# A four-layer graph network on one core: a last stage as one pipeline, seven slots in the node network, and padding rows written beside a pass

## The chip, the core and the metric

One core of a Trainium2 chip runs the whole program. The core has TensorE (PE: matrix products and turns of tiles, into 8 PSUM banks), VectorE (DVE), ScalarE (ACT), GpSimd (POOL, here the issuer of gathers and scatters by index), SyncE (SP, here the issuer of ordinary DMAs), and 16 DMA engines between its SBUF and the memory. The metric is the device time of one execution in microseconds; lower is better.

## What is computed

A residual network of four graph layers over 6,250 nodes of 128 numbers and 106,250 directed edges, sorted by dst (`_L0` to `_L3` below are cut to their sums):

```python
edge_index = jnp.stack([src, dst])
h = jnp.maximum(_layernorm(x), 0.0)
x = x + _L0_gnn_ref(h, edge_index, edge_attr_128, ...)   # sums of neighbours, small network
h = jnp.maximum(_layernorm(x), 0.0)
x = x + _L1_gnn_ref(h, edge_index, edge_weight1, ...)    # two attention layers, 4 heads, batch norm
h = jnp.maximum(_layernorm(x), 0.0)
x = x + _L2_gnn_ref(edge_index, h, edge_attr_128, ...)   # attention by src and by dst, node network
h = jnp.maximum(_layernorm(x), 0.0)
x = x + _L3_gnn_ref(h, edge_index, ...)

# _L3, whose end the change rewrites (row = src, col = dst)
e = relu((h[row] - h[col]) @ e_w1 + e_b1) @ e_w2 + e_b2
agg = segment_sum(e, row, num_segments=6250)
out = relu(concatenate([h, agg], axis=1) @ n_w1 + n_b1) @ n_w2 + n_b2

# _L2, its node network: three wide layers, u is one row per graph of nodes
x = concatenate([node_feat, sent, recv, glob], axis=1)
h = relu(layer_norm(x @ mw0 + mb0)); h = relu(layer_norm(h @ mw1 + mb1)); out = h @ mw2 + mb2
```

## The kernel before

The program is a row of stages (class `Phase`). In each stage every engine has its own program, written out by hand; the engines wait for each other by semaphores. A stage ends with a barrier of all engines, so it takes as long as its slowest engine. The helper `in_step(count, (lag, f), ...)` (L162) writes an engine's program: for step n it calls each `f` with n - lag, in the order in which they are given.

**Nodes** lie in NT = 49 tiles of 128 (the last holds 106); NTG = 56 with padding. `BUNCH` groups the 49 tiles by four: 13 bunches, the last of one tile.

**Edges** are ordered by node tile twice: by dst (`rows_by_dst`) and by src (`rows_by_src`). Each order has SLOTS = 118,784 rows, in 232 groups of 4 tiles of 128, of which 106,250 are edges. The other 12,534 are padding, which must be zeros with a -1 in the record's first place; PADS = 98 scatters of 128 rows write them. A row of `rows_by_src` has 260 numbers (1,040 bytes), and its last four are the record: node in the tile, the other node, weight, zero.

**Late rows.** The first stage makes each edge's row and scatters it into `rows_by_dst`; it stores what `rows_by_src` needs in the order of the edges. Class `LateRows` (L663) scatters this into `rows_by_src` later, on POOL, beside other stages: a chunk is one load and five scatters of 128 rows, and there are 166. `LATE` (L1545) says how many chunks go beside which stage: 66 beside `edges`, 7 beside `comb`, 24 beside `enter`, 40 and 29 beside the two `mix` stages. Beside the last of them, `mix1`, POOL goes on with the padding (L712 to L717), from a tile of zeros.

**The passes of layer 2** (`attend_pass`, L1100) follow, first by dst (`recv`), then by src (`sent`). For each group: SP loads the rows of the edges (`rows`, ring of 7), the stored one-hots (`hot`, ring of 6; in the pass by dst only) and the nodes' own rows (`own`, ring of 4); POOL gathers the other node's row for each edge (`gat`, ring of 4, four gathers a group); PE spreads own rows, sums and maxima by one-hot products; VectorE adds (`sum_z`, then `join_edge`), weighs and keeps states; SP stores states. VectorE's step n works on group n for `join_edge`, n - 1 for `sum_z`, n - 4 for `weigh`. SP's step n has `load_rows(n)`, which waits for `weighed` of group n - 7, then `load_hot(n-1)`, `load_own(n-1)` and `store_state(n-8)`. POOL's gathers of group g wait for `joined` and `summed_z` of group g - 4.

The pass by dst also reads the records of the other order (`rec_s`: 128 x 928 pieces of 16 bytes, 1.86 MB), because the pass by src needs them: SP issues that load at the pass's start (L1448), and VectorE takes the indices out of it at the end (L1318).

**The node network** (`layer_2_mlp`, L2487) runs over tiles one by one with S = 6 slots of loads and stores. `over_groups` wants a multiple of the slots, so it handles TILE_COUNT = 54 tiles, of which 49 hold nodes.

**Layer 3** (`layer_3`, L2806) makes a table, runs a pass by src that leaves each node's sums and degree in `acc` (in SBUF), and then has three node passes (`node_pass`, L1548), one after the other, each over 14 groups of four tiles: `l3_agg_` (sums times e_w2, plus degree times e_b2), `l3_inner` (h and agg times n_w1, plus bias, relu), `l3_out` (times n_w2, plus bias, plus x). Each stores its result to memory for the next. A last stage copies the result to the output. The trace drops digits from names: `l_agg_`, `l_inner`, `l_out` are these passes, `l_attend_recv` is the pass by dst of layer 2, `l_sum` the pass of layer 3.

## Time and profile before

| | us |
|---|---|
| median of 3 runs (lowest, highest) | 12619.32 (12613.41, 12624.43) |
| profiled execution | 12607.39 |
| its span | 12605.4 |
| stage `mix1` (with POOL's padding at its end) | 6325 to 6700 |
| layer-2 pass by dst | 6716 to 8377 |
| node network | 10112 to 10916 |
| three node passes and copy to the output | 12245 to 12605 |

Engine names in rows are PE (product), PEld (its weight load), DVE, ACT, POOL, SP; "SPq" or "POOLq" is the engine's queue issuing a DMA. `L1502` is line 1502 of the kernel before. `out<-in` are the program's names. `[79.73 <-DMA ...]` is the engine's idle time before the instruction, and what ended it. The granted clock is PE's, as a share of 2.4 GHz: 0.50 is 1.2 GHz.

### The profile page before, as it was taken

Reading aid. Unit: us, or ns where it says so; the run is one execution under the profiler, and the core shown is the slowest. Engines: PE = TensorE matmul, PEld = TensorE weight load, DVE = VectorE, ACT = ScalarE, POOL = GpSimd, SP = SyncE. Lnnn points to the kernel's source line nnn. Section 1 sums busy time; section 2 is a strip of 40 time slices with the busy share of each in tenths; the row PEclk is TensorE's granted clock in tenths of the full one; section 3 lists DMA queues with packets and bytes.
Section 4 is the critical chain, followed back from the end, with each engine's and each line's share of the span. In section 5 each row is a group of like instructions: output and inputs, shape, how many; then the busy total and the mean of one; then the engine's idle time right before and its main releaser. Section 6 shows DMA issues by size and latency. Waiting matters only on the chain. (4 is left out here: it accounts for less than half of the span.)

```text
span 12605.4 us, 197256 instructions
## 1 busy us (share of the span) xinstructions
PE 7955.9 (63%) x55829; PEld 5863.7 (47%) x55829; DVE 8117.0 (64%) x24665; ACT 4645.9 (37%) x11986; POOL 7740.6 (61%) x7609
## 2 busy tenths in 40 slices
PE   2666564444677734777622666646666589777777
PEld 1444454443455522555412555534454444455555
DVE  9720452222899966999864999969999857522220
ACT  1343112221466631766501333424444323233320
POOL 5777677776777757777575666646666400077750
PEclk7788785555899977999966888879999889789885
DMA  5999993336877767777768888877666611122232
GB/s 167 302 309 309 292 282 101 105 104 127 246 212 212 211 154 223 214 213 213 169 223 157 255 256 255 255 167 200 199 201 199 158 48 29 41 52 52 52 47 86
DMA packets 1997775, 2236.94 MB, mean 177 GB/s; under 512 B 331915, under 2 KB 1627296, under 8 KB 1996635
## 3 DMA queue, kind: packets, MB, share of 16 engines
q1 hardware_dynamic: 1631195, 1189.67, 32.4%
q0 software_dynamic: 365504, 1034.65, 30.6%
q8 instruction: 465, 7.62, 0.3%
q14 instruction: 611, 5.01, 0.1%
HBM read 1529.77 MB, written 696.92 MB: 177 GB/s over the span
## 5 line engine op out<-in xcount | busy, mean ns | idle before, releaser
L1502 POOL DMA_INDIRECT l_attend_rows<-pair_table,idx_d x1856 | 1943.6, 1047 | 630.4 <-issue 560.0
L746 POOL DMA_INDIRECT l_sum_gat<-l_hw,idx_s x928 | 908.4, 979 | 1298.2 <-DVEq L929 1012.6
L878 DVE TENSOR_TENSOR acc<-acc,bank 128x129 f32 x1392 | 404.0, 290 | 2005.2 <-PE bank L865 1800.8
L1502 POOL DMA_INDIRECT l_attend_sent_gat<-latent_table,idx_s x928 | 981.4, 1057 | 733.7 <-DVE l_attend_sent_prod L1210 390.6
L1502 POOL DMA_INDIRECT l_attend_recv_gat<-latent_table,idx_d x928 | 991.3, 1068 | 605.7 <-DVE l_attend_recv_prod L1210 355.2
L1417 ACT CAST l_attend_lines<-bank 128x512 bf16<-128x512 f32 x1856 | 1030.5, 580 | 167.6 <-PE bank L1364 93.6
L746 POOL DMA_INDIRECT l_neigh_x<-y,idx_d x928 | 885.3, 954 | 303.0 <-issue 281.6
L639 POOL DMA_INDIRECT rows_by_dst<-edges_row,edges_pos_d x830 | 827.4, 997 | 266.8 <-issue 245.0
L1361 PE MATMUL bank<-ident_bf,l_attend_hot 128*128 128x512 bf16 x1856 | 719.3, 388 | 380.3 <-ACT l_attend_lines L1417 379.5
L865 PE MATMUL bank<-l_neigh_x,l_neigh_oh 128*128 128x129 f32 x1856 | 477.8, 438 | 619.3 <-issue 606.3
L865 PEld LDWEIGHTS bank<-l_neigh_x,l_neigh_oh 128*128 128x128 f32 x1856 | 415.6, 329 | 674.2 <-issue 674.2
L1364 PE MATMUL bank<-ident_bf,l_attend_line_bf 128*128 128x128 bf16 x7424 | 723.5, 220 | 0.0
L1383 PE MATMUL bank<-l_attend_w,l_attend_oh 128*128 128x136 f32 x3712 | 550.7, 292 | 242.2 <-ACT l_attend_oh L1404 215.1
L1364 PEld LDWEIGHTS bank<-ident_bf,l_attend_line_bf 128*128 128x128 bf16 x7424 | 574.7, 98 | 225.1 <-issue 9.1
L1383 PE MATMUL bank<-l_attend_recv_w,l_attend_recv_oh 128*128 128x130 f32 x1856 | 320.7, 326 | 463.8 <-DVE l_attend_recv_w L1283 357.2
L1383 PEld LDWEIGHTS bank<-l_attend_w,l_attend_oh 128*128 128x128 f32 x3712 | 471.2, 193 | 305.5 <-ACT l_attend_oh L1404 268.4
L464 PE MATMUL bank<-edges_w_edge,edges_attr_t 128*128 128x256 f32 x1660 | 545.4, 491 | 51.2 <-ACT edges_attr_t L486 43.4
L1348 PE MATMUL bank<-l_attend_own,l_attend_hot 128*128 128x132 bf16 x5568 | 411.3, 224 | 161.9 <-DMA l_attend_own<-own_pair 120.3
L1383 PEld LDWEIGHTS bank<-l_attend_recv_w,l_attend_recv_oh 128*128 128x128 f32 x1856 | 275.5, 227 | 496.0 <-issue 496.0
L689 POOL DMA_INDIRECT rows_by_src<-mix_late_row,pos_s x345 | 414.8, 1202 | 115.2 <-issue 104.1
L464 PEld LDWEIGHTS bank<-edges_w_edge,edges_attr_t 128*128 128x128 f32 x1660 | 396.9, 249 | 170.8 <-ACT edges_attr_t L486 100.3
L962 PE MATMUL bank<-l_sum_gat,neg_ident 128*128 128x512 f32 x464 | 294.3, 719 | 283.0 <-DMA l_sum_gat<-l_hw,idx_s 259.3
(496 smaller groups left out, 23636.4 us busy)
## 6 DMA issues: line engine op xcount, KB each, us to landing
l_attend_hot<-one_hots_by_dst SPq DMA_DIRECT2D x464, 256.0 KB
l_attend_recv_rows<-rows_by_dst SPq DMA_DIRECT2D x232, 512.0 KB
l_attend_sent_rows<-rows_by_src SPq DMA_DIRECT2D x232, 512.0 KB
rows_by_edge<-edges_row SPq DMA_DIRECT2D x166, 650.0 KB
l_attend_own<-own_pair SPq DMA_DIRECT2D x928, 99.0 KB
states<-l_attend_state SPq DMA_DIRECT2D x464, 136.0 KB
l_edges_x<-rows_by_dst SPq DMA_DIRECT2D x232, 264.0 KB
one_hots_by_dst<-l_neigh_hot SPq DMA_DIRECT2D x232, 256.0 KB, 2.4
```

The costliest lines, as they stand in the source:

```text
L464: last = nc.tensor.matmul(b[:, (c % 2) * 2 * D:(c % 2 + 1) * 2 * D], attr_t[half][:, c, :], w_edge[:, :], start=True, stop=True)
L639: pool.indirect_dma_start(out=kit.rows_d[:, :], out_offset=bass.IndirectOffsetOnAxis(ap=index, axis=0), in_=src, in_offset=None, **(dict(b ...
L689: pool.indirect_dma_start(out=kit.rows_s[:, :], out_offset=bass.IndirectOffsetOnAxis(ap=index, axis=0), in_=src, in_offset=None, **(dict(b ...
L746: pool.indirect_dma_start(out=self.gat[u][:, c, 0:self.width], out_offset=None, in_=self.table, in_offset=bass.IndirectOffsetOnAxis(ap=sel ...
L865: last = kit.nc.tensor.matmul(bank[:, at:at + width], oh[:, c, :], x[:, c, :], start=c % K == 0, stop=c % K == K - 1)
L878: kit.nc.vector.tensor_tensor(into, into, kit.bank[g.u][:, k * width:(k + 1) * width], ALU.add).then_inc(added[g.u], 1)
L1348: last = nc.tensor.matmul(into, hot[g % HOT][:, 1, c, :], own[g % OWN][:, c // K, k, :], start=layer == 1 and k == 0, stop=k == 2 and (lay ...
L1361: nc.tensor.matmul(bank[:, k * H * P:(k + 1) * H * P], hot[g % HOT][:, 0, c, :], kit.ident4_bf[:, 0:H, :], start=True, stop=False)
L1364: last = nc.tensor.matmul(bank[:, at:at + P], line_bf[g % 3][:, c, h:h + 1].broadcast_to([P, P]), kit.ident4_bf[:, 0, :], start=False, sto ...
L1383: last = nc.tensor.matmul(SUMS[:, at:at + W], oh[g % OH][:, c, :], w[g % 2][:, c, :], start=c % K == 0, stop=c % K == K - 1)
L1417: nc.scalar.copy(lines[g % 2][:, q * PER:(q + 1) * PER, :], MAX_BANK[n % 2][:, :].rearrange("p (c e) -> p c e", c=PER)).then_inc(copied, 1)
L1502: pool.indirect_dma_start(out=into[g % n][:, c, :], out_offset=None, in_=table, in_offset=bass.IndirectOffsetOnAxis(ap=index[:, g * G + c: ...
```

## The change

It has five parts.

*Padding.* The 98 padding scatters and their tile of zeros leave `LateRows`. A class `LatePads` has them, and the layer-2 pass by dst runs it: POOL fills the row at the pass's start, and after the four gathers of each of the groups 4 to 101 it issues one padding scatter.

*Records.* SP issues the load of the records no longer at the start, but in the step with `store_state(110)`, behind a wait for all padding scatters.

*Chunks.* `enter` gets 23 chunks in place of 24, the `mix` stages 36 and 34 in place of 40 and 29.

*Node network.* S = 7, so TILE_COUNT = 49; what alternated by slot now alternates by tile number.

*End.* The three node passes and the copy become one stage, `l3_end` (`finish_layer_3`). It first makes w_sums = e_w2 @ n_w1[128:] and b_sums = e_b2 @ n_w1[128:], so that the sums in `acc` go straight into the inner layer. Each bunch goes through four steps on PE (`turn` h and the sums; `multiply`; `turn_inner`; `multiply_inner`), and the result, added to x, goes to the output directly.

```diff
@@ class LateRows
             if last == CHUNKS_IN:
                 pool.dma_start(rest[:, :], kit.rest_by_edge[:, :]).then_inc(rest_in, 16)
-                pool.memset(zero[:, :], 0.0).then_inc(zeroed, 1)
-                pool.wait_ge(zeroed, 1)
-                pool.memset(zero[:, SROW - REC:SROW - REC + 1], -1.0).then_inc(zeroed, 1)
-                pool.wait_ge(zeroed, 2)
-                for c in range(PADS):
-                    scatter(pool, zero[:, :], kit.pads_s[:, c:c + 1], pads_gone, skip=True)
                 pool.wait_ge(rest_in, 16)
+class LatePads:
...
+    def begin(self, pool):
+        pool.memset(self.row[:, :], 0.0).then_inc(self.zeroed, 1)
+        pool.wait_ge(self.zeroed, 1)
+        pool.memset(self.row[:, SROW - REC:SROW - REC + 1], -1.0).then_inc(self.zeroed, 1)
+        pool.wait_ge(self.zeroed, 2)
+
+    def scatter(self, pool, c):
+        pool.indirect_dma_start(
+            out=self.kit.rows_s[:, :], out_offset=bass.IndirectOffsetOnAxis(ap=self.kit.pads_s[:, c:c + 1], axis=0), in_=self.row[:, :], in_offset=None,
+            bounds_check=SLOTS - 1, oob_is_err=False).then_inc(self.gone, 16)
@@ attend_pass, SP
-            if records:
-                sp.dma_start(kit.rec_s[:, :, :], kit.rows_s[:, SROW - REC:SROW].rearrange("(c p) f -> p c f", p=P)).then_inc(recs_in, 16)
+
+            def load_records(g):
+                if records and g == RECORDS_AT:
+                    sp.wait_ge(pads.gone, PADS * 16)
+                    sp.dma_start(kit.rec_s[:, :, :], kit.rows_s[:, SROW - REC:SROW].rearrange("(c p) f -> p c f", p=P)).then_inc(recs_in, 16)
...
-                in_step(GROUPS, (0, load_rows), *((lag + 1, f) for lag, f in loads), (1, load_own), (8, store_state))
+                in_step(GROUPS, (0, load_rows), *((lag + 1, f) for lag, f in loads), (1, load_own), (8, store_state), (8, load_records))
@@ attend_pass, POOL
+            if records:
+                pads.begin(pool)
             for g in range(GROUPS):
...
+                if records and n <= g < n + PADS:
+                    pads.scatter(pool, g - n)
@@
-LATE = {"edges": 66, "comb": 7, "enter": 24, "mix": (40, 29)}
+LATE = {"edges": 66, "comb": 7, "enter": 23, "mix": (36, 34)}
+RECORDS_AT = 110
@@ layer_2_mlp
-    S = 6
+    S = 7
@@ layer_3
+def finish_layer_3(kit, ins, x3, h3, out):
...
+        @block.sync
...
+            def load(g):
+                t, m = BUNCH[g]
+                if g >= 4:
+                    sp.wait_ge(copied, 2 * (g - 3))
+                sp.dma_start(h[g % 4][:, 0:m, :], tiles_of_rows(h3, t, m)).then_inc(h_in[g % 4], 16)
+                if g >= 4:
+                    sp.wait_ge(gone[g % 4], 16 * (g // 4))
+                sp.dma_start(x[g % 4][:, 0:m, :], tiles_of_rows(x3, t, m)).then_inc(x_in[g % 4], 16)
+
+            def store(g):
+                t, m = BUNCH[g]
+                sp.wait_ge(added, 2 * (g + 1))
...
+            for g in range(3):
+                load(g)
+
+            def load_ahead(g):
+                if g + 3 < N:
+                    load(g + 3)
+
+            in_step(N, (1, store), (0, load_ahead))
...
+            def turn(g):
+                t, m = BUNCH[g]
+                pe.wait_ge(h_in[g % 4], 16 * (g // 4 + 1))
+                if g:
+                    pe.wait_ge(copied, 2 * g)
+                for c in range(m):
+                    nc.tensor.transpose(kit.bank[0][:, c * P:(c + 1) * P], h[g % 4][:, c, :], kit.ident[:, :])
+                    last = nc.tensor.transpose(kit.bank[1][:, c * P:(c + 1) * P], kit.acc[:, t + c, 0:D], kit.ident[:, :])
+                last.then_inc(turned, 1)
...
+            in_step(N, (0, turn), (1, multiply), (2, turn_inner), (3, multiply_inner))
...
+            in_step(N, (0, copy), (2, relu))
...
+            in_step(N, (1, add_degree), (3, add_x))
```

What stands on POOL's queue at the end of the second `mix` stage and the start of the pass by dst, before (`rows_by_src<-mix_late_row` are late rows, `mix_late_zero` the padding):

```order
L699 DMA mix_late_row<-rows_by_edge 128x1300
L689 DMA rows_by_src<-mix_late_row,pos_s 118784x260 x15
L711 DMA mix_late_rest<-rest_by_edge 10x260
L712 MEMSET mix_late_zero 128x260
L714 MEMSET mix_late_zero 128x1
L689 DMA rows_by_src<-mix_late_zero,pads_s 118784x260 x98
L689 DMA rows_by_src<-mix_late_rest,pos_s 118784x260
```


And in the changed kernel, the same place, up to the first groups of the pass (`gat` are gathers, `pad_row` the padding):

```order
L688 DMA rows_by_src<-mix_late_row,pos_s 118784x260 x15
L709 DMA mix_late_rest<-rest_by_edge 10x260
L688 DMA rows_by_src<-mix_late_rest,pos_s 118784x260
L229 UNCONDITIONAL_BRANCH
L232 ISA x2
L1511 UNCONDITIONAL_BRANCH
L729 MEMSET l_attend_recv_pad_row 128x260
L731 MEMSET l_attend_recv_pad_row 128x1
L1523 DMA l_attend_recv_gat<-latent_table,idx_d 128x256 x20
L735 DMA rows_by_src<-l_attend_recv_pad_row,pads_s 118784x260
L1523 DMA l_attend_recv_gat<-latent_table,idx_d 128x256 x4
L735 DMA rows_by_src<-l_attend_recv_pad_row,pads_s 118784x260
```


The padding stands between the gathers now, one behind four, and the barrier (L229, L232) comes right behind the last late rows.

SP's queue at the start of the pass by dst, before (`rec_s` is the record load, `rows`, `hot`, `own` the loads of a group):

```order
L1446 DMA states<-l_attend_recv_none 128x130
L1448 DMA rec_s<-rows_by_src 128x928x4
L1469 DMA l_attend_recv_rows<-rows_by_dst 128x4x256 x2
L1465 DMA l_attend_recv_hot<-one_hots_by_dst 128x1024
L1453 TENSOR_LOAD tile_d
L1459 ISA
L1459 DMA l_attend_recv_own<-own_latent 128x384
```


And in the changed kernel, around the step in which the record load stands now (the row load behind it is that of group 119):

```order
L1488 DMA l_attend_recv_rows<-rows_by_dst 128x4x256
L1484 DMA l_attend_recv_hot<-one_hots_by_dst 128x1024
L1478 ISA
L1478 DMA l_attend_recv_own<-own_latent 128x384
L1478 ISA
L1478 DMA l_attend_recv_own<-own_latent 128x384
L1492 DMA states<-l_attend_recv_state 128x2x130
L1467 DMA rec_s<-rows_by_src 128x928x4
L1488 DMA l_attend_recv_rows<-rows_by_dst 128x4x256
L1484 DMA l_attend_recv_hot<-one_hots_by_dst 128x1024
```


The record load stands ahead of the one-hots and own rows of group 118 and of the rows of group 119.

SP's queue at the end of the program, before (`l_out` is the last node pass, then the copy):

```order
L1614 DMA x<-l_out_x 128x4x128
L1607 DMA l_out_u<-l_u 128x4x128
L1607 DMA l_out_x<-x 128x4x128
L1614 DMA x<-l_out_x 128x4x128 x2
L229 UNCONDITIONAL_BRANCH
L2871 UNCONDITIONAL_BRANCH
L2873 DMA out_x<-x 64x12500
```


And in the stage `l3_end` of the changed kernel, from the last load ahead of the first store:

```order
L2883 DMA l_end_h<-h 128x4x128
L2886 DMA l_end_x<-x 128x4x128
L2893 DMA out_x<-l_end_x 128x4x128
L2883 DMA l_end_h<-h 128x4x128
L2886 DMA l_end_x<-x 128x4x128
L2893 DMA out_x<-l_end_x 128x4x128
```


From the second step on a load of `h` stands right behind a store: the first is that of bunch 4, behind the store of bunch 0.

## Rows read from the trace of the kernel before

**Rows 1.** The page, first part: busy us and share of the span, by engine

```profile
PE 7955.9 (63%) x55829; PEld 5863.7 (47%) x55829; DVE 8117.0 (64%) x24665; ACT 4645.9 (37%) x11986; POOL 7740.6 (61%) x7609
```

**Rows 2.** Windows, eight stretches: length, busy us per engine, granted clock, DMA share, GB/s

```profile
1842.00:1854.00 12.00, 7.01 (x55) 5.94 (x54) 10.90 (x28) 2.93 (x5) 9.27 (x11) 1.00 0.87 259
4905.00:4966.60 61.60, 0.00 (x0) 0.00 (x0) 0.00 (x0) 0.00 (x0) 47.88 (x53) 0.50 0.58 190
6578.00:6700.20 122.20, 0.00 (x0) 0.00 (x0) 0.00 (x0) 0.00 (x0) 93.23 (x96) 0.50 0.30 105
7000.00:7600.00 600.00, 401.93 (x3534) 315.41 (x3534) 576.33 (x1951) 239.18 (x651) 398.89 (x372) 0.89 0.87 255
10200.00:10800.00 600.00, 588.52 (x1970) 298.07 (x1969) 429.54 (x1267) 233.93 (x657) 0.00 (x0) 1.00 0.10 30
12245.20:12315.20 70.00, 44.35 (x168) 34.96 (x168) 26.96 (x70) 8.19 (x14) 0.00 (x0) 0.51 0.18 55
12315.20:12474.50 159.30, 132.54 (x448) 101.77 (x448) 11.34 (x42) 15.03 (x28) 0.00 (x0) 0.50 0.24 70
12474.50:12592.70 118.20, 96.78 (x280) 65.86 (x280) 11.28 (x42) 8.19 (x14) 0.00 (x0) 0.50 0.32 94
```

**Rows 3.** The tile `mix_late_zero`: ns min/median/max, first and last start; idle time

```profile
L689 POOL DMA_INDIRECT rows_by_src<-mix_late_zero,pads_s x98: 972/972/1177, 6573.9 to 6698.0; - x98
L712 POOL MEMSET mix_late_zero<- x1: 333/333/333, 6572.6 to 6572.6; 128x260 f32 x1
...
  issue: 29.6, 97
```

**Rows 4.** Order of time, 6699 to 6798 us: start, length, engine, line, operation

```profile
6699.32 0.88 POOL L689 DMA_INDIRECT rows_by_src<-mix_late_rest,pos_s  x1 [0.31 <-issue]
...
6716.02 0.06 DVE L1178 MEMSET l_attend_recv_running<- 128x2 f32 x1 [138.99 <-PEq L233]
...
6717.83 0.69 SPq L1448 DMA_DIRECT2D rec_s<-rows_by_src  x1
...
6718.56 75.75 SPq L1469 DMA_DIRECT2D l_attend_recv_rows<-rows_by_dst  x2
...
6797.12 0.69 DVE L1204 TENSOR_TENSOR l_attend_recv_rows<-l_attend_recv_rows,l_attend_recv_gat 128x512 f32<-128x512 f32 x1 [79.73 <-DMA l_attend_recv_rows<-rows_by_dst]
```

**Rows 5.** Order of time, start of the pass by src

```profile
8402.03 0.06 DVE L1178 MEMSET l_attend_sent_running<- 128x2 f32 x1 [12.95 <-PEq L233]
...
8412.26 0.69 DVE L1204 TENSOR_TENSOR l_attend_sent_rows<-l_attend_sent_rows,l_attend_sent_gat 128x512 f32<-128x512 f32 x1 [8.10 <-DMA l_attend_sent_gat<-latent_table,idx_s]
```

**Rows 6.** POOL by line, 7000 to 7600 us: busy, mean ns, idle, releasers

```profile
L1502 POOL DMA_INDIRECT l_attend_recv_gat<-latent_table,idx_d x372 | 399.4, 1074 | 201.4 <-DVE l_attend_recv_prod L1210 110.3 <-issue 91.1
```

**Rows 7.** DMA issues of two stretches: count, KB each, median us to landing

```profile
l_neigh_x<-y,idx_d POOLq DMA_INDIRECT x928, 2.6
...
l_u<-l_inner_out SPq DMA_DIRECT2D x14, 256.0 KB, 2.2
```

**Rows 8.** POOL by line, 4905.0 to 4966.6 us

```profile
L689 POOL DMA_INDIRECT rows_by_src<-mix_late_row,pos_s x46 | 44.3, 963 | 14.0 <-issue 13.7 <-DMA rows_by_src<-mix_late_row,pos_s 0.3
L699 POOL DMA_DIRECT2D mix_late_row<-rows_by_edge x7 | 4.0, 575 | 0.0
```

**Rows 9.** PE by line, 10200 to 10800 us, the products of the node network

```profile
L2728 PE MATMUL bank<-mlp_mw,mlp_part_t 128*128 128x512 f32 x264 | 120.6, 592 | 0.0
```

**Rows 10.** Order of time, PE, start of the stage `comb`

```profile
1832.72 1.94 PE L1759 MATMUL bank<-ident,acc 128*128 128x128 f32 x8 [4.29 <-PEq L233]
...
1838.85 0.60 PE L1759 MATMUL bank<-ident,acc 128*128 128x128 f32 x4
```

**Rows 11.** VectorE by line and form, stage `comb`

```profile
L1793 DVE SCALAR_TENSOR_TENSOR comb_out<-b_sums,acc,comb_out 128x128 f32<-128x128 f32 x49 | 14.0, 347 | 0.5
```

**Rows 12.** Order of time in the second last node pass

```profile
12367.74 0.50 SPq L1607 DMA_DIRECT2D l_inner_agg<-l_agg  x1
...
12371.09 0.06 DVE L1637 MEMSET l_inner_mark<- 1x1 f32 x1 [6.05 <-DMA l_inner_agg<-l_agg]
```

More of the change, by code:

```diff
@@ L760, in __init__, with index @@
         self.u = offset % slots
+    @property
+    def index(self):
+        return self.it * self.slots + self.offset
     def value(self, mult, add):
@@ L2803, in _, with layer_3 @@
                         (3, square_last), (1, copy_hid(0)), (2, relu_hid(1)), (3, root_last), (2, copy_hid(1)), (3, relu_last), slots=S, count=TILE_COUNT)
[L2806 removed]
+def layer_3(kit, ins, x3, h3, out, own):
     nc, v = kit.nc, kit.nc.vector
[L2809 removed]
+    hw = kit.dram("l3_hw", (NTG * P, D))
     def tables(dve, s, g, t, banks):
@@ L2818, in layer_3 @@
     sum_pass(kit, "l3_sum", True, table=hw, own=own)
-    def take_sums(dve, s, g, t):
-        s.link(v.tensor_copy(t["sums"][:, :, :], kit.acc[:, bass.ds(g.times(G), G), 0:D]))
-        s.link(v.tensor_tensor(t["out"][:, :, :], degree(kit, g, t), each(t["b2"]), ALU.mult))
-    def add_bias(dve, s, g, t, banks):
-        s.link(v.tensor_tensor(t["out"][:, :, :], t["out"][:, :, :], by_tile(banks[0]), ALU.add))
-    node_pass(kit, "l3_agg_", {}, ["sums"], {"w2": ins["L3_gnn_e_w2"]}, [([(0, "w2")], None)], [("out", agg)],
-              scratch=("sums", "out"), wide={"b2": ins["L3_gnn_e_b2"]}, before=take_sums, after=add_bias, steps=(2, 1))
```

176 lines of the change are left out of this document (137 added, 39 removed).

## The prediction, made before the changed kernel ran

> **What bounds the kernel now.** I read the page's first part for the whole, then the busy time of each engine stage by stage, then, where one stage looked bound by something odd, the order of time there. Over the whole span no engine is busy for two thirds of it [rows 1], so there is no one bound: the kernel is a row of stages with a barrier between any two, and each stage has its own limit. Five places matter here.
>
> 1. The end of the second `mix` stage. From 6578.0 to 6700.2 us PE, VectorE and ScalarE run nothing at all and POOL is busy for 93 us [rows 2]: it issues the 98 scatters of padding rows, one each 0.972 + 0.30 us [rows 3]. The barrier waits for POOL.
> 2. The start of the layer-2 pass by dst. VectorE clears its tiles at 6716.02 us and does its first real work at 6797.12; between them stands one DMA, the records (`rec_s`), issued at 6717.83, and the two row loads behind it, whose issue takes 75.75 us [rows 4]. The same code without that load, in the pass by src, goes from 8402.03 to 8412.26 [rows 5].
> 3. The middle of that pass is VectorE's: 576 of 600 us busy, 93 groups, so 6.45 us a group, with the DMA engines at 0.87 [rows 2, 6].
> 4. The node network (`mlp`) is PE's: 588.5 of 600 us at the full clock [rows 2].
> 5. The last three node passes and the copy to the output, 12245.2 to 12605.4 us, 360 us: PE's granted clock is 0.50 or 0.51 all through (1.2 GHz), and the other engines are mostly idle [rows 2].
>
> **The change part by part**, against the profiled execution (12607.4 us, of which the span is 12605.4).
>
> *Padding rows leave the mix stage.* Two memsets, 98 scatters and their gaps go, from 6572.6 to 6699.3 us: 126.7 us [rows 3, 4]. POOL is the only engine there, so all of it is on the path.
>
> *Chunks of late rows move.* A chunk is five scatters and one load. In the tail of the first mix stage 46 scatters and 7 loads took 44.3 + 14.0 + 4.0 us [rows 8], so one chunk is 5 x 1.27 + 0.57 = 6.9 us. The second mix stage gets five more (+34.5), the first loses four (-27.6), `enter` one (-6.9): the sum is 0. This holds if POOL still ends last in all three. In the first mix stage no other engine has worked since 4905 us [rows 2], and 4966.6 - 27.6 = 4939; in the second POOL would end near 6608, 30 us after the others. So it holds, and the padding's 126.7 us stay whole.
>
> *The record load leaves the start of the pass.* 81.1 us there become the 10.2 us of the pass by src, plus about 1 us because POOL now writes its padding row (0.33 us for the larger memset, and two waits) ahead of its first gather: -70 us [rows 3, 4, 5].
>
> *The record load arrives in the pass.* It is issued after the loads of step 118 on SP. The row load of step 118 waits for `weighed` of group 111, which VectorE does at the end of its step 115; so the load starts there. It took 77.5 us with nothing but 16 gathers beside it, by the 75.75 us for which the next issue stood [rows 4]. Behind it on SP stand the rows of group 119, the one-hots and own rows of group 118, and the stores of states. VectorE can do steps 116 to 118 from what has landed (3 x 6.45 = 19 us) and then needs the own rows of 118, which land some 3 us after the record load is through, and PE's 2 us on them: 77.5 + 5 - 19 = +63 us, in round numbers +65, since steps start with a part of 115 behind them. Lower bound: 0, if the pieces of 16 bytes and the loads behind them went side by side; the 75.75 us speak against it. Upper bound: 90, if its own transfer took a third longer beside a pass that keeps the DMA engines at 0.87. So the load is not hidden; it has moved, and with the item before it gives only about 5 us.
>
> *The padding scatters arrive in the pass.* One for each of groups 4 to 101, behind the group's four gathers on POOL; VectorE waits for later gathers only. Four gathers take 399.4 / 93 = 4.29 us of POOL and 4 x 0.30 of gap, 5.5 of the 6.45 us; POOL's wait for VectorE is about 1 us a group [rows 6]. A fifth issue costs 1.07 + 0.30 = 1.37 (1.25 without the lengthening that a gather meets here): POOL needs 6.87 us, 0.41 more than VectorE, 40 us in 98 groups (28 by the lower price). But gathers run ahead: a slot is freed three steps before the join that reads it, about 22 us, of which POOL takes 5.5 and the landing 2.6 to 3 [rows 6, 7], so some 14 us of lateness cost nothing. That leaves 14 to 26 us; I take +24, since the DMA engines are asked for more too. From below: 0. From above: the mix stage's padding stretch shows what 98 scatters ask of the DMA engines, 0.30 of them over 122 us, so about 0.4 us of all sixteen per scatter [rows 2], which lifts 0.87 to 0.93; if half of it came through, it is another 20 us.
>
> *Seven slots in the node network.* The tile count is a multiple of the slots: 54 before, 49 now. In 600 us PE did 264 products of three a tile and two passes each, so 44 tiles, 13.64 us a tile, PE busy for 98% [rows 2, 9]. Five tiles less: -68 us. The number of slots itself changes nothing, since nobody waits for a load there.
>
> *The end.* Before: 360.2 us, 70.0 + 159.3 + 118.2 for the three passes and 12.7 for the copy [rows 2]. Now 13 bunches of four tiles go through four steps on PE. PE's work for a bunch is 8 turns, 8 products in 16 instructions, 4 turns, and 4 products in 8. At 1.2 GHz eight turns take 1.94 us, at 2.4 GHz four take 0.60 [rows 10], and a product instruction has the same form and is taken alike; with the gaps between them I reckon 2.2 + 3.75 + 1.05 + 1.85 = 8.8 us at the lower clock and about 4.7 at the higher. VectorE needs three sums over 512 columns at 0.69 us and four over 128 at 0.35 that overlap, 3.3 us [rows 4, 11]. So PE looks like the bound at 13 x 4.7 to 8.8. It is not: **a loop closes through the loads.** SP issues store(n-1) and only behind it the load of bunch n+3. The store waits for the last add of bunch n-1, which needs PE's last product of its step n+2; and PE's step n+3 begins with turning bunch n+3. So from the fourth bunch on, each step is PE's turns and products (2.2 + 3.75), then VectorE's work for one bunch and its adds for another (3.8, PE's other work lies beside), then a wake and the store's issue on SP (0.5), and the landing of 256 KB, which from the issue took 12371.09 - 12367.74 = 3.3 us for the slower of two [rows 12], 2.9 taken: 5.95 + 3.8 + 0.5 + 2.9 = 13.2 us. At the higher clock it is 3.1 + 3.4 + 0.5 + 2.9 = 9.9. Nine steps do this. The weights and their product take about 8.5 us first, three steps fill (17 or 9.5 us), the drain and the last store (2.2 us to land [rows 7]) 18.5 or 11. The stage: 8.5 + 17 + 9 x 13.2 + 18.5 = 163 us at the lower clock, 118 at the higher.
>
> Which clock? `l_agg`, with PE busy for 44 of 70 us, and `l_inner`, with 132.5 of 159, stayed at 0.50; the `comb` stage, whose step is close to the new one (turns of accumulated sums, then products, a continuous run), rose after six us of work and stayed at 1.00 with PE busy for 7 of 12 us [rows 2, 10]. The new stage has long runs, but stands idle for 4 us in each step. I take 155, nearer the lower clock: 155 - 360 = -205 us.
>
> The Trainium skill, "TensorE: Matmul & The Clock Gate", section "What's actually happening", says that the throttled clock is the default and that activity releases it. By that rule alone the denser stage would go to the higher clock and the term would be -242; `l_inner` at 0.50 with PE busy for 83% of its time does not bear that out [rows 2].
>
> **Sum:** -126.7 + 0 - 70 + 65 + 24 - 68 - 205 = -381 us. The profiled execution becomes 12226 us; against the median of the runs, 12619.3, it is **12238 us**.
>
> **Rivals.**
>
> *The end at the higher clock.* All as above, but the end at 118 us: 12238 - 37 = 12201. For it: `comb`. Against it: the idle 4 us of each step.
>
> *The record load is hidden.* The loads behind it pass it, or the lookahead covers it: the +65 falls away, 12173. For it: other DMAs in flight make way elsewhere in the pass. Against it: 75.75 us for two issues.
>
> *The pass feels the padding in full.* POOL's lateness and a longer landing give +100 in place of +24: 12314. For it: DMA engines at 0.87 before, and 0.41 us a group that POOL doesn't have.
>
> *Slower than before.* One mechanism: each scatter into 128 scattered rows of 1,040 bytes holds the gathers behind it on POOL's queue until it has landed. It decides where the group becomes longer by 381 / 98 = 3.9 us over what I allow; with 5 us, the change is +108: 12728. Against it: in the mix stage 98 such scatters followed each other at 1.28 us [rows 3].
>
> *The change does not do what it says* would be padding that is still last somewhere: with POOL last in the second mix stage by 30 us, some of the 126.7 could be won only by moving chunks back, and that is in the sum.
>
> **How the numbers follow.** The forecast, within about 30 us: 0.60. Higher clock at the end: 0.15. Record load hidden: 0.08. Padding felt in full: 0.10. Slower: 0.02. The rest, 0.05, is a sum of small misses, still far on the fast side. 0.2% of this kernel is 25 us, about what a measurement tells from no change. So faster 0.97, same 0.01, slower 0.02. The range for 8 in 10 takes in the first rival and half of the third, and leaves out the second and the rest: 12175 to 12305.
>
> **What would show it.** In the profile after: no stretch of POOL alone over 40 us before the pass by dst; its first join about 11 us after the clears; from group 4 to 101 a group of 6.5 to 6.9 us; one hole of about 65 us in VectorE's work, near group 118, with a long issue on SP; 13.6 us less per tile taken away in the node network, at clock 1.00; at the end a step of 10 to 13 us with PE waiting for the DMA of `l_end_h` at each. I am wrong if the hole isn't there, if the end shows no wait of PE for `l_end_h`, or if a group with padding is longer than 7.2 us.

## The result, and the profile after

The changed kernel takes 12193.27 us (median of 4 runs, 12172.47 to 12206.25) against 12619.2 of the kernel before: a ratio of 0.9661, 95% interval 0.9644 to 0.9678, 426 us less. The forecast was 12238, the range 12175 to 12305. The profiled execution has a span of 12204.5 us (before 12605.4), so 400.9 us are to be found in the two traces; the forecast had -381.

From one stage's first instruction to the next one's (each stage begins with instructions on tiles of its own name), worked out from the traces; each row of passes is the sum of two of them:

```
us                          before    after   difference   predicted
up to the stage enter      3100.0   3119.4      +19.4          0
enter                       179.4    172.0       -7.4         -6.9
mix, first layer            330.5    300.2      -30.3        -27.6
mix, second layer           391.5    299.8      -91.7        +34.5 - 126.7
two passes of first layers 2714.7   2708.2       -6.5          0
second layer's two passes  3395.5   3398.4       +2.9        -70 + 65 + 24
mlp                         806.5    738.4      -68.1        -68
tables, sums               1327.1   1328.3       +1.2          0
the end                     360.2    139.9     -220.3       -205
```

These are the windows of the kernel after that answer to [rows 2]: the tails of the two mix stages, the pass with padding, its hole, the node network, the end (length, busy us by engine, granted clock, DMA share, GB/s).

```profile
4905.00:4950.70 45.70, 0.85 (x1) 0.00 (x0) 6.80 (x18) 0.00 (x0) 30.90 (x34) 0.54 0.61 190
6570.00:6599.60 29.60, 0.00 (x0) 0.00 (x0) 0.00 (x0) 0.00 (x0) 9.81 (x12) 0.50 0.14 47
6681.00:7328.00 647.00, 431.92 (x3782) 338.73 (x3780) 619.59 (x2093) 256.89 (x698) 493.39 (x496) 0.89 0.95 275
7366.00:7433.00 67.00, 3.72 (x24) 3.27 (x24) 8.62 (x30) 3.05 (x9) 7.02 (x6) 0.54 1.72 42
10100.00:10700.00 600.00, 588.49 (x1970) 298.15 (x1969) 429.29 (x1268) 234.04 (x657) 0.00 (x0) 1.00 0.10 29
12064.60:12204.50 139.90, 77.06 (x446) 73.85 (x446) 38.50 (x88) 21.47 (x42) 0.00 (x0) 0.72 0.26 72
```

The 122 us of POOL alone in the second mix stage are gone. The node network reads as before, 1970 PE instructions in 600 us: the tiles cost the same and there are five fewer. The start of the pass by dst, in the order of time, answers to [rows 4]:

```profile
6599.56 0.31 POOL L729 MEMSET l_attend_recv_pad_row<- 128x260 f32 x1 [15.68 <-POOLq L233]
6599.63 0.06 DVE L1194 MEMSET l_attend_recv_running<- 128x2 f32 x1 [45.02 <-PEq L233]
...
6610.02 0.69 DVE L1220 TENSOR_TENSOR l_attend_recv_rows<-l_attend_recv_rows,l_attend_recv_gat 128x512 f32<-128x512 f32 x1 [9.02 <-DMA l_attend_recv_gat<-latent_table,idx_d]
```

That is 10.5 us from the stage's first instruction to the first join, where 81.1 stood. What left the start stands in the middle. SP's DMA queue (start, length, line):

```profile
7357.16 0.70 SPq L1467 DMA_DIRECT2D rec_s<-rows_by_src  x1
7360.98 72.23 SPq L1488 DMA_DIRECT2D l_attend_recv_rows<-rows_by_dst  x1
7433.31 0.45 SPq L1484 DMA_DIRECT2D l_attend_recv_hot<-one_hots_by_dst  x1
```

The issue behind the record load takes 72.23 us where its like took 0.38, and VectorE, which is otherwise busy for 96% of its time here, stands still:

```profile
7375.05 0.29 DVE L1308 TENSOR_TENSOR l_attend_recv_scaled<-l_attend_recv_state,l_attend_recv_keep 128x130 f32<-128x130 f32 x1
7441.82 0.69 DVE L1226 TENSOR_TENSOR l_attend_recv_prod<-bank,l_attend_recv_gat 128x512 f32<-128x512 f32 x1 [66.48 <-PE bank L1364]
```

```profile
7438.45 2.05 PE L1356 MATMUL bank<-l_attend_recv_rows,ident 128*128 128x512 f32 x2 [67.33 <-issue]
```

VectorE waits for this step of PE, which by the program needs the one-hots and the own rows of the group. Both are issued on SP behind that row load, at 7433.31 and 7433.95 us; which of them PE waits for last the trace does not name. The cost is 66.48 us; predicted were 65.

Now POOL by line, 6650 to 7250 us, the padding among the gathers; it answers to [rows 6] (busy, mean ns, idle before it and what ended that):

```profile
L1523 POOL DMA_INDIRECT l_attend_recv_gat<-latent_table,idx_d x370 | 366.6, 991 | 112.7 <-issue 112.7
L735 POOL DMA_INDIRECT rows_by_src<-l_attend_recv_pad_row,pads_s x92 | 93.0, 1010 | 28.1 <-issue 28.1
```

POOL never waits for VectorE in this window: busy and idle, all of it the gap of 0.30 us before each issue, fill the 600 us. A gather has become shorter, 991 ns in place of 1074. Last the end stage. PE in the order of time and SP's queue, one turn of the ring, then the waits of the stage (total, times, longest):

```profile
12129.83 0.48 PE L2924 MATMUL bank<-ident,l_end_h 128*128 128x128 f32 x1 [5.47 <-DMA l_end_h<-h]
12142.13 0.47 PE L2924 MATMUL bank<-ident,l_end_h 128*128 128x128 f32 x1 [5.22 <-DMA l_end_h<-h]
```

```profile
12138.55 0.38 SPq L2893 DMA_DIRECT2D out_x<-l_end_x  x1
12138.97 0.51 SPq L2883 DMA_DIRECT2D l_end_h<-h  x1
```

```profile
PE bank L2924 <- DMA l_end_h<-h: 47.5, 9, 5.6
```

The store of the bunch before (L2893) is issued, then the load (L2883), and 3.16 us after the load's issue PE wakes. This turn is 12142.13 - 12129.83 = 12.3 us; nine turns have the wait, and from one wake to the next they take 11.4 to 12.3 us.

### The profile page after: what moved, and what is told of

It is laid out like the page before. It is cut to its first block and busy times, and to the rows that moved or that the text cites. A ratio compares the mean times of both kernels' runs of the same rounds, so it can differ in the third digit from the quotient of the medians.

```text
span 12204.5 us, 195172 instructions
## 1 busy us (share of the span) xinstructions
PE 7709.7 (63%) x55154; PEld 5705.6 (47%) x55154; DVE 8052.9 (66%) x24454; ACT 4613.4 (38%) x11897; POOL 7716.4 (63%) x7609
## 5 line engine op out<-in xcount | busy, mean ns | idle before, releaser
L1523 POOL DMA_INDIRECT l_attend_recv_gat<-latent_table,idx_d x928 | 960.9, 1035 | 490.7 <-issue 253.7
L1433 ACT CAST l_attend_lines<-bank 128x512 bf16<-128x512 f32 x1856 | 1032.6, 581 | 168.3 <-PE bank L1380 94.1
L1035 ACT ACTIVATE l_neigh_hot<-bank 128x512 bf16<-128x512 f32 x232 | 138.5, 597 | 909.5 <-PE bank L872 909.5
```

The costliest lines, as they stand in the source:

```text
L1433: nc.scalar.copy(lines[g % 2][:, q * PER:(q + 1) * PER, :], MAX_BANK[n % 2][:, :].rearrange("p (c e) -> p c e", c=PER)).then_inc(copied, 1)
L1523: pool.indirect_dma_start(out=into[g % n][:, c, :], out_offset=None, in_=table, in_offset=bass.IndirectOffsetOnAxis(ap=index[:, g * G + c: ...
```

## The experiments

Stage times of each profile, all in us, from first instruction to first instruction (the passes are the second layer's two together):

```
                  up to enter  enter  mix 1  mix 2  passes   mlp    end    total
before               3100.0    179.4  330.5  391.5  3395.5  806.5  360.2  12619.2
after                3119.4    172.0  300.2  299.8  3398.4  738.4  139.9  12193.3
h_first              3105.3    173.8  299.8  301.4  3397.1  738.7   94.1  12164.8
spread               3113.9    172.6  300.1  299.1  3337.8  737.9  139.0  12141.4
both                 3106.4    173.0  302.5  301.1  3333.9  738.5   94.7  12093.5
pads_twice           3107.3    171.7  300.5  300.7  3558.9  737.1  141.4  12355.6
pads_back            3124.5    172.2  300.5  426.9  3387.6  737.5  139.9  12340.2
pads_recs_back       3105.6    172.2  300.7  425.2  3390.6  738.1  139.0  12319.6
late_back            3118.9    179.0  330.2  266.6  3393.5  738.1  140.3  12214.0
six                  3113.8    171.9  301.1  300.7  3389.6  806.0  139.1  12263.4
rec_act              3112.3    172.4  300.7  302.1  3326.1  739.0  138.3  12135.7
deep                 3106.0    171.7  297.6  300.6  3331.1  738.6   72.8  12064.1
best                 3109.3    173.1  301.3  300.5  3329.0  738.9   70.3  12060.6
```

The totals are medians of four runs for the kernels before and after, h_first, spread, both, deep and best, single runs for the rest; each kernel has one profile. So small parts are read from the stages, not from the totals.

**h_first: the load of h ahead of the store.**

```
-            in_step(N, (1, store), (0, load_ahead))
+            in_step(N, (0, load_ahead), (1, store), (0, load_x_ahead))
```

`load` is split for this: it loads h alone, and `load_x` loads x.

> One edit in the end stage: SP issues the load of h of bunch n+3 ahead of the store of bunch n-1, and the load of x behind it. My theory, that the end is a ring in which the load of h waits on SP for the store of the bunch before last and so reaches PE late (after: 139.9 us for twelve turns, PE idle 5.2 to 5.5 us at L2924 in each turn, PE busy 77.1): the stage takes 75 to 95 us, no turn has a wait of PE at L2924 for l_end_h over 1 us, and the total is 45 to 65 us under the kernel after (12193), near 12140. Rival 1, the turn is bound by something else behind the load (the chain DVE, ACT, store, gather of the next): the wait moves to another line and the stage falls by at most 25 us. Rival 2, x or the buffers of h are late in its place: no change within 5 us.

Measured: 94.1 us in place of 139.9, so -45.8, and a ratio to before of 0.963 (0.9614 to 0.9646). By the medians the kernel is 28.5 us shorter, by the ratios (0.9661 and 0.963) 39 us, both less than the 45 to 65 that I expected of the total. The waits of the stage:

```profile
PE bank L2932 <- DMA l_end_h<-h: 16.3, 4, 4.2
SPq L2889 <- DMA out_x<-l_end_x: 19.2, 9, 2.5
SPq L2883 <- ACT l_end_both_t L2981: 3.3, 1, 3.3
```

The ring was what bound the stage, but my claim that no wait of over 1 us stays is wrong: four turns still have one of some 4 us. SP's second row shows why. The load of x takes the buffer of the store just issued, so SP waits for that store to land, and the next load of h stands behind.

**spread: the record load in 116 pieces.**

```
-                if records and g == RECORDS_AT:
-                    sp.wait_ge(pads.gone, PADS * 16)
-                    sp.dma_start(kit.rec_s[:, :, :], ...).then_inc(recs_in, 16)
+                k = (g - RECORDS_AT) * 8
+                if records and 0 <= k < TILES:
+                    if k == 0:
+                        sp.wait_ge(pads.gone, PADS * 16)
+                    sp.dma_start(kit.rec_s[:, k:k + 8, :], ...).then_inc(recs_in, 16)
```

> The record load of the pass by dst (one transfer of 118,784 pieces of 16 bytes, landed after 77.0 us) is cut into 116 transfers of 8 columns, one in each group from 110 to 225. Theory A, it stops the pass only because the row load of the next group is queued behind it on the same queue and 16 engines (after: the ten groups around it take 131.8 us against 64.6), and spread out it fits beside the pass: no hole, the pass 60 to 67 us shorter, total near 12128. Theory B, the engines must work off 77 us of small pieces in any case, and the pass has no room for them (its DMA share is 0.87 to 0.95 already): each group from 110 on is 0.4 to 0.65 us longer, the gain is 0 to 20 us, total 12173 to 12193. Between them: a group of 6.46 us stays bound by POOL at 6.5 and hides most, then 40 to 60.

Measured: groups 110 to 120 take 64.6 us in place of 131.8, and the 90 groups behind them, all with a piece, 581.2 against 582.2; the passes are 60.6 us shorter, the median 51.9; the ratio to before is 0.9611 (0.9595 to 0.9627). Theory A holds, the pieces cost nothing in the pace. The window of 600 us from 7400 in this kernel, to be held against the fourth of [rows 2], where VectorE was busy for 576.33 us at a DMA share of 0.87:

```profile
7400.00:8000.00 600.00, 399.33 (x3544) 313.94 (x3541) 576.69 (x1953) 239.84 (x653) 398.20 (x373) 0.90 0.95 258
```

VectorE is as busy as ever (576.69 us), while the DMA share stands at 0.95. A share of 0.87 was no sign that the engines had nothing to give.

**both: the two together.**

> The two edits together: h of the end stage loaded ahead of the store, and the record load cut into 116 pieces. The stages lie 2000 us apart, so the gains must add: by my theories 105 to 130 us under the kernel after, 12065 to 12090; by the rivals 0 to 45 us.

Measured: 12093.54 us, 99.7 under the kernel after by the medians, ratio to before 0.9574 (0.9558 to 0.9590). The stages give -64.5 and -45.2, 109.7 together, within the 105 to 130 expected; the total of 12093.5 lies 3.5 us above its range. They add, as stages with a barrier between them should.

**pads_twice: a second padding scatter in each group.**

```
+                if records and n < g <= n + PADS:
+                    pool.wait_ge(pads.gone, 16 * (2 * (g - n) - 1))
+                    pads.scatter(pool, g - n - 1)
```

> Each padding scatter of the pass by dst is issued a second time, one group later and behind a wait for the first (196 in place of 98), with the same rows, so nothing is computed otherwise. The pass with one scatter in each group takes 6.46 us a group against 6.42 before, so one costs 4.5 us in all. Theory, POOL stood idle before and is exactly full with five operations (4 x 1.29 + 1.31 = 6.5 us): the second finds no room, each group becomes 7.6 to 7.9 us, and groups 4 to 102 take 110 to 140 us more. Rival, POOL is not the bound and its gathers shorten again (they did from 1074 to 991 ns when the first scatter came in): 0 to 30 us. Second rival, the DMA engines are the bound: between, 30 to 80 us, with DVE waiting for landings and not POOL full.

Measured: the 90 groups from 10 to 100 take 730.9 us against 585.0 in the kernel after, 8.12 us a group; the passes go from 3398.4 to 3558.9, +160.5. POOL by line, 6700 to 7200 us:

```profile
L1523 POOL DMA_INDIRECT l_attend_recv_gat<-latent_table,idx_d x248 | 255.1, 1029 | 75.6 <-issue 70.7 <-DMA rows_by_src<-l_attend_recv_pad_row,pads_s 4.9
L735 POOL DMA_INDIRECT rows_by_src<-l_attend_recv_pad_row,pads_s x122 | 132.8, 1088 | 37.6 <-issue 36.7 <-DVE l_attend_recv_prod L1226 0.9
```

Busy and idle add to 501 of 500 us, and nearly all the idle is the gap of 0.30 us between two issues: POOL is full, 4 x 1.33 + 2 x 1.39 = 8.1 us a group. The DMA share fell to 0.79 in these 500 us (0.95 in the kernel after, 6650 to 7250 us), which speaks against the second rival. The theory holds, at a price 20 us above its upper end, since every operation also got longer (1029 and 1088 ns for 991 and 1010). So the first scatter took POOL's last free place.

**pads_back: the padding in the mix stage again,** the record load still at group 110.

```
+                pads.begin(pool)
+                for c in range(PADS):
+                    pads.scatter(pool, c)
                 pool.wait_ge(rest_in, 16)
...
-                if records and n <= g < n + PADS:
-                    pads.scatter(pool, g - n)
```

> The 98 padding scatters go back to POOL in the second layer's stage mix; the record load stays beside group 110 of the pass. Theory: they cost what the prediction took out, the stage from mix to the start of the pass is 119 to 131 us longer than in the kernel after (299.8), and the ten-group periods from 4 to 102 fall from 64.6 to 66 back to 64.2, 3 to 8 us in all; total 12305 to 12325. Rival: the stage mix is bound by something else and its POOL had room: under 60 us longer. Group 110 keeps its hole of 67 us in both.

Measured: the mix stage is 127.1 us longer (426.9 for 299.8). The total of the one run, 12340, is 15 us above what I expected, with the stages up to `enter` at 3124.5, the longest of all the profiles. Its tile, and the same scatters in the kernel after (ns min/median/max, first and last start):

```profile
L740 POOL DMA_INDIRECT rows_by_src<-mix_pad_row,pads_s x98: 972/973/1012, 6595.9 to 6720.4; - x98
```

```profile
L735 POOL DMA_INDIRECT rows_by_src<-l_attend_recv_pad_row,pads_s x98: 1010/1010/1262, 6626.6 to 7258.4; - x98
```

Groups 10 to 100 take 582.1 us without the padding (582.6 in the next kernel, 581.3 before), and with it 583.2 to 586.8 in the nine kernels that have it once, 584.7 in the mean. So 90 scatters cost some 3 us of pace. The two passes together, with the scatter of their ends, are 2.0 to 10.8 us shorter than in the four kernels with padding and the hole (3389.6, 3393.5, 3397.1, 3398.4).

**pads_recs_back: the record load at the start of the pass too.**

```
+            if records:
+                sp.dma_start(kit.rec_s[:, :, :], ...).then_inc(recs_in, 16)
...
-                in_step(..., (8, store_state), (8, load_records))
+                in_step(..., (8, store_state))
```

> As the one before, and the record load goes back to the start of the pass by dst. Theory, moving it within the pass only moves one stop of the same size: the first group is joined 80 to 83 us after the pass starts in place of 10.5, groups 110 to 120 take 64.4 in place of 131, and the sum of the pass stays within 6 us. Rival, at the start the load hides what else must be set up: the pass gets 10 to 20 us shorter.

Measured: the first join comes 81.0 us after the stage's start, groups 110 to 120 take 64.5 us, and the passes are 3.0 us longer than in pads_back. The stop is 70 us at the start and 67 in the middle. The 3.0 us are less than the 9 by which kernels with the same code there differ (3389.6 to 3398.4), so the runs show no gain of the move as such.

**late_back: the old shares of late rows.**

```
-    "enter": 23, "mix": (36, 34)
+    "enter": 24, "mix": (40, 29)
```

> The shares of late rows among the stages go back to 24 in enter, 40 and 29 in the two mixes, with the padding beside the pass: 5 of 93 chunks move from the second mix to the first and to enter. Theory, POOL's operations cost 1.38 us wherever they stand (5.5 us a chunk is four such): enter longer by 5 to 7 us, first mix longer by 20 to 28, second mix shorter by 28 to 35, the sum within 6 us. Rival, the stages have different floors and one of them swallows its part: a sum off by over 10.

Measured: +7.0, +30.0, -33.2, together +3.8, the second 2 us above its range. A chunk is worth 7.0, 7.5 and 6.6 us in the three stages, near the 6.9 of the prediction and not the 5.5 of the expectation, which counted four operations where there are five scatters and a load. The sum is within the 6 us expected, so the move is neutral.

**six: six slots in the node network.**

```
-    S = 7
+    S = 6
```

> Six slots in the node network in place of seven, nothing else. Theory, the network runs tile after tile of 13.64 us whatever the slots and seven save five of 54: the stage goes from 738.4 to 804 to 808 us. Rival, part of the gain came with something else in the change: under 790.

Measured: 806.0 us, +67.6.

**deep: six buffers of h and x,** loaded five bunches ahead, on top of both.

```
+    DEEP = 6
-        h = [ph.sb(f"h{u}", [P, G, D]) for u in range(4)]
-        x = [ph.sb(f"x{u}", [P, G, D]) for u in range(4)]
+        h = [ph.sb(f"h{u}", [P, G, D]) for u in range(DEEP)]
+        x = [ph.sb(f"x{u}", [P, G, D]) for u in range(DEEP)]
...
-                if g + 3 < N:
-                    load(g + 3)
+                if g + DEEP - 1 < N:
+                    load(g + DEEP - 1)
```

> The kernel both, with six buffers of h and of x in the end stage in place of four, loaded five bunches ahead in place of three. In both, SP waits before each load of x for the store that it has just issued to land (19.3 us in all, 9 times), the next load of h stands behind that wait, and PE waits 4.1 to 4.4 us for h in four turns. Theory, with six buffers the store waited for is three turns old: no wait of SP on out_x before the last bunch and no wait of PE on l_end_h behind the first bunches, the stage falls from 94.7 to 74 to 84 us, the total to 12070 to 12085. Rival, PE itself with its 61.8 busy us and the chain of four stages bounds it: 90 to 95 us. Nothing else moves.

Measured: 72.8 us, 12064.12 in all, both just below what I expected; ratio to before 0.9559 (0.9543 to 0.9575). The first waits of the list, and SP's:

```profile
DVE l_end_inner L3006 <- PE bank L2947: 29.1, 12, 19.5
ACT l_end_both_t L2984 <- PE bank L2936: 19.3, 13, 3.4
```

```profile
SPq L2892 <- DMA out_x<-l_end_x: 22.1, 7, 4.8
```

Of PE's waits for h one of 1.4 us is left, where the kernel `both` has 16.5 us in four. SP's wait for out_x has not gone, though I had expected that it would: SP is early now, and PE hardly waits for what it loads. From the fourth bunch to the eleventh every step takes PE 3.99 us at a granted clock of 1.00, with no wait, so there PE is the bound. Its largest wait in the stage is the one for the weights at the start, 9.1 us.

**rec_act: the record load in one piece, issued by ACT.**

```
-                    sp.wait_ge(pads.gone, PADS * 16)
-                    sp.dma_start(kit.rec_s[:, :, :], ...).then_inc(recs_in, 16)
+                    act.wait_ge(pads.gone, PADS * 16)
+                    act.dma_start(kit.rec_s[:, :, :], ...).then_inc(recs_in, 16)
```

> The kernel after with one edit: the record load is issued by ACT on its own queue, still as one transfer of 118,784 pieces at group 110. Theory A, the hole is the order of SP's queue (its next instruction, the row load at L1488, took 72.23 us in place of 0.38): with the loads of rows on a queue without it, the ten groups around 110 take 65 to 80 us in place of 131.8. Theory B, the 16 engines work off the small pieces ahead of all else that is issued later, whatever the queue: 120 to 140 us, and the row load is issued in 0.4 us but lands 60 to 77 us later. Between them, if the engines take turns between queues: 80 to 120.

Measured, in one run: the ten groups take 64.4 us, and the 30 from group 118, which the transfer lies beside, 193.5, as many as at other places of the pass (193.9 for 120 to 150 in the kernel after); there is no hole. The passes are 72.3 us shorter, 11.7 more than with the pieces in spread. That lead is not shown to be the queue's: with the pieces the passes took 3331.1 to 3337.8 us, with ACT's load 3326.1 and, in best, 3329.0. The DMA issues between 7330 and 7450 us (KB, median us to landing), and the queues from 7357 to 7540:

```profile
rec_s<-rows_by_src ACTq DMA_DIRECT2D x1, 1856.0 KB, 182.0
```

```profile
q1 hardware_dynamic: 34676, 31.45, 50.8%
q10 hardware_dynamic: 118071, 1.89, 38.7%
q0 software_dynamic: 5417, 14.80, 26.2%
```

In the kernel after the same transfer landed after 77.0 us with the pass at a stand; here it takes 182 us beside a pass that keeps its pace. The 118,071 small pieces of q10 share the engines with SP's loads (q1) and POOL's gathers (q0). Theory A, at the lower end of its range; the third case, engines that take turns and so slow the pass, is out as far as the pace goes.

The Trainium skill, "DMA: Bandwidth & Descriptors", section "Queues, rings and completion order", says that each DMA engine goes round between the queues that have work for it, packet by packet. The three queues of these rows, busy side by side, agree with that. Their shares add to 116%, since the times of packets lie over each other; so a share near 1 does not say that the engines are full.

**best: what gained, together.** Built from the edits of h_first, deep and rec_act.

> The edits that gained, together, with the record load as in rec_act: issued by ACT in one piece at group 110, h ahead of the store and six buffers in the end stage. By the stages of the runs before: the pass by dst up to the node network 3326 to 3331 us, the end stage 73; against the kernel after (12193) about 70 and 66 us less, total 12050 to 12070, ratio to before 0.955 +- 0.001. If the load on ACT's queue gained by a chance of that one run, the pass is 3338 as with the spread load, total 12064 as for deep.

Measured: 12060.63 us, ratio to before 0.9559 (0.9543 to 0.9575), 132.6 us under the kernel after. The passes take 3329.0 us and the end 70.3. Against deep the difference in the total lies within the scatter of either.

## Why the prediction was right

The measured median lies 45 us below the forecast: inside the range, outside the 30 us to which I gave 0.60, and nearer to the rival of the higher clock at the end (12201) than to the main case. That nearness is chance: the end brought 15 us of the gain that I had not forecast, the pass 16.

**Padding out of the mix stage, -126.7.** Right: pads_back puts it back for 127.1.

**Chunks of late rows, 0.** Right: the three stages changed by -7.4, -30.3 and, by pads_back against before, +35.4, and late_back gives +3.8.

**The record load leaves the start, -70.** Right: 81.1 became 10.5, -70.6.

**The record load in the middle, +65.** Right in size, 66.48 us of VectorE's idle time, and in mechanism: rec_act keeps the transfer and changes only its queue, and the hole is gone. The upper bound of 90 took a transfer that is slow because the pass goes on beside it. Such a transfer is slower by more than a third, 182 us in rec_act, but then the pass doesn't stand; and where the pass stands the transfer takes 77.0.

**The padding beside the pass, +24.** This is one of the two terms that were mis-sized, the other is the end; it measures some 3 us in the pace and 2 to 11 in all. Its step that failed is "POOL needs 6.87 us, 0.41 more than VectorE". I took the gathers at the mean of [rows 6] and added a scatter. The order of time shows what that mean is made of. POOL in the kernel before, one group:

```profile
7003.51 0.94 POOL L1502 DMA_INDIRECT l_attend_recv_gat<-latent_table,idx_d  x1 [1.22 <-DVE l_attend_recv_prod L1210]
7004.76 0.95 POOL L1502 DMA_INDIRECT l_attend_recv_gat<-latent_table,idx_d  x1 [0.30 <-issue]
7006.01 1.39 POOL L1502 DMA_INDIRECT l_attend_recv_gat<-latent_table,idx_d  x1 [0.30 <-issue]
7007.71 0.95 POOL L1502 DMA_INDIRECT l_attend_recv_gat<-latent_table,idx_d  x1 [0.30 <-issue]
```

And in the kernel after:

```profile
7006.87 0.97 POOL L1523 DMA_INDIRECT l_attend_recv_gat<-latent_table,idx_d  x1 [0.30 <-issue]
7008.15 0.95 POOL L1523 DMA_INDIRECT l_attend_recv_gat<-latent_table,idx_d  x1 [0.30 <-issue]
7009.40 0.94 POOL L1523 DMA_INDIRECT l_attend_recv_gat<-latent_table,idx_d  x1 [0.30 <-issue]
7010.65 1.13 POOL L1523 DMA_INDIRECT l_attend_recv_gat<-latent_table,idx_d  x1 [0.30 <-issue]
7012.08 1.01 POOL L735 DMA_INDIRECT rows_by_src<-l_attend_recv_pad_row,pads_s  x1 [0.30 <-issue]
```

Where POOL waits for VectorE once a group, about one gather in four takes 1.39 us; where it runs free, the median is 0.957, and few are that long (22 of 407). So the room was 6.45 - 4 x (0.96 + 0.30) = 1.41 us, and the scatter asks for 1.01 + 0.30 = 1.31. It fits, with nothing left: by the mean of 0.991 the five ask for 4 x 1.29 + 1.31 = 6.47 us, and a group takes 585.0 / 90 = 6.50 where it took 6.46. What makes the one gather long no run isolates; seen is that it keeps step with VectorE in the rows before, and mostly goes when POOL no longer waits for it.

The Trainium skill, "SBUF — State Buffer", section "SBUF: two separate sides", says that VectorE and GpSimd share a pair of ports, which for some kinds of instruction one of them holds to its end while the other is blocked. That would fit a gather that keeps step with VectorE and is 0.44 us longer, but none of the runs here tests it.

**Seven slots, -68.** Right: -68.1, and six gives it back with +67.6.

**The end, -205.** -220.3. The ring through the loads is right, h_first shows it, but what I added up to 163 us at the lower clock measured 139.9. The start up to PE's first wake in the ring took 30.0 us where 8.5 + 17 + 13.2 = 38.7 stood, the eight turns from there to the last wake 94.3 where 105.6 stood, the rest 15.6 where 18.5 stood. The turn was mis-sized mostly in its parts. This is the end of PE's part and the start of VectorE's in the turn shown above, then windows of 2 us through the same turn:

```profile
12134.58 0.63 PE L2936 MATMUL bank<-l_end_w_sums,l_end_both_t 128*128 128x128 f32 x2
12135.26 0.69 DVE L2995 TENSOR_TENSOR l_end_inner<-bank,l_end_b 128x512 f32<-128x512 f32 x1 [8.93 <-PE bank L2936]
```

```profile
12129.80:12131.80 2.00, 1.97 (x9) 1.97 (x10) 0.00 (x0) 0.00 (x0) 0.00 (x0) 0.50 0.50 131
12131.80:12133.80 2.00, 2.00 (x12) 2.00 (x11) 0.00 (x0) 1.07 (x2) 0.00 (x0) 0.50 0.00 0
12133.80:12135.80 2.00, 2.00 (x11) 2.00 (x11) 0.54 (x1) 0.00 (x0) 0.00 (x0) 0.50 0.00 0
12135.80:12137.80 2.00, 1.11 (x10) 0.92 (x8) 1.89 (x6) 0.60 (x1) 0.00 (x0) 0.99 0.00 0
12137.80:12139.80 2.00, 0.00 (x0) 0.00 (x0) 0.69 (x1) 0.00 (x0) 0.00 (x0) 0.86 0.15 44
12139.80:12142.10 2.30, 0.00 (x0) 0.00 (x0) 0.00 (x0) 0.00 (x0) 0.00 (x0) 0.50 0.70 194
```

PE's turns and products, the part on the ring, take 5.38 us (5.95 forecast), all at 0.50 (1.2 GHz); VectorE's, up to the store's issue, 3.34 (3.8); the issues and the landing 3.58 (0.5 + 2.9). That is 12.3 us at the lower clock, not 13.2. The higher clock comes only behind PE's part, where it wins the ring nothing, and is gone again in the wait. In every second turn PE's part has a mean clock of 0.58 to 0.61 and takes 4.6 to 4.8 us, so that the mean turn is 11.8. The clock did more at the start, where PE's part took 2.8 us at 1.00 in the two steps before the first wait. So "nearer the lower clock" (155 us) was right for the ring; 139.9 lies midway between 163 and 118 because the parts were shorter than I had them and the start ran at the higher clock.

What a wait costs is seen in the kernel `both`: behind one of the four, PE's part takes 4.4 to 5.1 us, in the steps between 2.82 at 1.00. Over the stage the mean clock was 0.72 (after), 0.84 (h_first) and 0.86 (deep), and PE's busy time for its 446 instructions 77.1, 61.8 and 55.4 us. So a wait of PE costs more than its own length: with 15 us of waits gone, deep's stage was 21.9 us shorter than that of both.

**What I had at 0 and was not.** The stages up to enter, in which nothing changes, are 19.4 us longer in the profiled execution, 14.1 of them in the two that sum the edges of the first graph layer and work on the sums. In the twelve other kernels these two take 558.0 to 573.2 us and before 556.2; the longest are pads_back and the kernel after. So most of the 14.1 is scatter between executions. Whether all of it is stays open: the one profile of the kernel before is the shortest of the thirteen, here and up to enter (3100.0 against 3105.3 to 3124.5). In the sum it hid that the changed stages gained more than forecast.

None of the rivals came about as stated. The higher clock came before the ring and beside it, hardly in it, and the record load was hidden only in other kernels, in pieces or from another queue.

## What to carry to other kernels

In this kernel a long DMA of small pieces stopped what was issued behind it on the same queue, though the engines had room for both; moving it in time moved the stop (67 us at group 110, 70 at the start), and cutting it into pieces between the other loads, or issuing it on a queue on which nobody waits, removed it. Why the next issue stands for 72 us no run isolates. Before giving an engine one more operation, take the durations of its operations where it runs free from the order of time, and not the mean, which may hold longer ones that go away. And in a pipeline of loads, work and stores on one queue, issue the load before the store, and have enough buffers that a store has landed before its buffer is filled again: here that halved a stage of 140 us that no engine filled.

## What the hardware showed that I had not expected

- A DMA share of 0.87 left room: 118,784 pieces of 16 bytes went through in 182 us beside a pass with the same pace, and in 116 transfers they lifted the share to 0.95 at the same pace too.
- The 16 engines served three queues at once. With the record load on SP's queue it took 77 us and the pass stood; with it on ACT's, SP's queue q1 had 50.8% and POOL's q0 26.2% beside its 38.7%.
- POOL's gather took 0.95 us in free run and 1.39 about once a group when in step with VectorE; with two scatters a group in place of one, the means of gathers and scatters rose by 4 and 8% (to 1029 and 1088 ns).
- PE's granted clock changed level within every turn of 11.4 to 12.3 us of the end stage; its mean over the stage was the higher the less PE waited (0.72, 0.84, 0.86).
